# An aggregate copied out of PSUM whole, and spread to its block-diagonal form later and from SBUF

### Which function is being tuned?

```python
h = gelu(cond @ W0 + b0); h = gelu(h @ W1 + b1)
att = softmax(h @ W2 + b2)                               # 128 x 8
agg_w = einsum('bk,koi->boi', att, weight[..., 0])       # 128 x 32 x 32
agg_b = att @ bias_k
y = einsum('boi,bih->boh', agg_w, x) + agg_b[:, :, None]
out = x + y @ W_base.T + moe_lora(y, gate_W, A, B)       # top 2 of 8 experts, rank 8
```

### What was edited?

The aggregate is copied as it stands from its two banks to a new SBUF buffer `agg_c`, one bank by ScalarE and one by VectorE. Tiles 0 and 1 are spread from PSUM as before. Tiles 2 to 7 are spread from `agg_c` by both engines, after `y` of tile 1. Tiles 8 to 31 are spread from `agg_c` by ScalarE alone, a quarter in each of its steps 1 to 4. TensorE's first low half waits for the two copies; `mix(2)` waits for tiles 2 to 7, `mix(8)` for the rest. One more group of four steps stands outside the loops of TensorE and ScalarE.

```diff
-    FIRST, OTHERS = slice(0, 2), slice(2, TILES)
+    FIRST, SECOND, THIRD = slice(0, 2), slice(2, 8), slice(8, TILES)
...
+        agg_c = sb("agg_c", [P, 2, D])
...
-                src = ps[o * CH:(o + 1) * CH, 4:6, :].rearrange("p a n -> p (a n)") \
+                src = agg[o * CH:(o + 1) * CH].rearrange("p a n -> p (a n)") \
...
# ScalarE
-            spread(FIRST)
+            def spread(agg, tiles, each, done):
+                for o in each:
+                    for dst, src in agg_pieces(agg, o, tiles):
+                        nc.scalar.copy(dst, src).then_inc(done, 1)
+
+            spread(ps[:, 4:6], FIRST, (2, 3), agg_by_act)
...
             yhi(0, 0)
+            nc.scalar.copy(agg_c[:, 0], ps[:, 4]).then_inc(aggc_by_act, 1)
+            yhi(1, 1)
             w_row_sums(2)
             w_row_sums(3)
-            spread(OTHERS)
-            yhi(1, 1)
+            act.wait_ge(aggc_by_act, 1)
+            act.wait_ge(aggc_by_dve, 1)
+            spread(agg_c, SECOND, (2, 3), agg_by_act)
...
-            def step(t, k, first, last):
+            def step(t, k, first, last, third=None):
...
                 exp_gap(t, k)
+                if third is not None:
+                    spread(agg_c, THIRD, (third,), third_done)
                 if not last:
                     yhi(t + 2, k)
...
-                step(k, k, k == 0, False)
-            with act.Fori(1, GROUPS - 1) as g:
+                step(k, k, k == 0, False, k - 1 if k > 0 else None)
+            step(SLOTS, 0, False, False, OPB - 1)
+            for k in range(1, SLOTS):
+                step(SLOTS + k, k, False, False)
+            with act.Fori(2, GROUPS - 1) as g:
...
# VectorE
             ylo(0, 0)
-            spread(OTHERS)
+            nc.vector.tensor_copy(agg_c[:, 1], ps[:, 5]).then_inc(aggc_by_dve, 1)
             ylo(1, 1)
+            dve.wait_ge(aggc_by_act, 1)
+            dve.wait_ge(aggc_by_dve, 1)
+            spread(agg_c, SECOND)
...
# TensorE, step
                 if first:
                     sums()
                     turn_b()
-                    pe.wait_ge(agg_by_act, 4 * SPT)
-                    pe.wait_ge(agg_by_dve, 4 * SPT)
+                    pe.wait_ge(aggc_by_act, 1)
+                    pe.wait_ge(aggc_by_dve, 1)
...
                 base(t, k, out, cols, range(2, 3), lo_known=True)
+                if first:
+                    pe.wait_ge(agg_by_act, 4 * SPT)
+                    pe.wait_ge(agg_by_dve, 4 * SPT)
+                if third:
+                    pe.wait_ge(third_done, OPB * SPT)
                 mix(t + 2, (k + 2) % SLOTS, turn + (1 if k >= SLOTS - 2 else 0))
...
-            with pe.Fori(1, GROUPS - 1) as g:
+            for k in range(SLOTS):
+                step(SLOTS + k, k, 1, False, False, k == 2)
+            with pe.Fori(2, GROUPS - 1) as g:
```

More of the change, by code:

```diff
@@ L141, in adaln_moe_ffn_kernel @@
         aggT_ps, agg_by_act, agg_by_dve = sem("aggT_ps"), sem("agg_by_act"), sem("agg_by_dve")
+        aggc_by_act, aggc_by_dve, third_done = sem("aggc_by_act"), sem("aggc_by_dve"), sem("third_done")
         aggb_ps, aggb_ready = sem("aggb_ps"), sem("aggb_ready")
@@ L243, in _, with agg_pieces @@
             nc.gpsimd.tensor_copy(b_twice[:, :, 1], b_nat[:]).then_inc(b_copied, 1)
-        def agg_pieces(o, tiles):
+        def agg_pieces(agg, o, tiles):
             for s in range(SPT):
-                src = ps[o * CH:(o + 1) * CH, 4:6, :].rearrange("p a n -> p (a n)") \
+                src = agg[o * CH:(o + 1) * CH].rearrange("p a n -> p (a n)") \
                     .rearrange("p (j t s) -> p s t j", s=SPT, t=TILES)[:, s, tiles]
@@ L406, in _, with spread @@
             dve.wait_ge(aggT_ps, 1)
-            def spread(tiles):
+            def spread(agg, tiles):
                 for o in (0, 1):
-                    for dst, src in agg_pieces(o, tiles):
+                    for dst, src in agg_pieces(agg, o, tiles):
                         nc.vector.tensor_copy(dst, src).then_inc(agg_by_dve, 1)
-            spread(FIRST)
+            spread(ps[:, 4:6], FIRST)
             w_lo(2)
@@ L643, in sums, with step @@
                 last.then_inc(wsum_ps, 1)
-            def step(t, k, turn, first, peeled):
+            def step(t, k, turn, first, peeled, third=False):
                 if first:
```

### What did one profiled run look like?

The page is one execution under the profiler, slowest core; times in us unless marked ns, Lnnn a source line. Parts: engine busy times, 40 slices in busy tenths (PEclk is TensorE's granted clock), DMA queues, the critical chain, the costliest instruction groups (busy, mean ns, idle before and its releaser), DMA issues.

```text
span 174.9 us, 4017 instructions
## 1 busy us (share of the span) xinstructions
PE 164.1 (94%) x1251; PEld 159.4 (91%) x1251; DVE 151.5 (87%) x615; ACT 50.8 (29%) x139; POOL 5.9 (3%) x18
## 2 busy tenths in 40 slices
PE   6876699999999999999999999999999999999991
PEld 4665698999999999999999999999999999999980
DVE  6598879998888898998988898889989898898893
ACT  3489952122222222222221222222221222212210
POOL 7211000000000000000000000000000000000000
PEclk9999999999999999999999999999999999999997
DMA  2785002333332323342222343422333333331104
GB/s 61 230 194 135 4 0 62 120 124 122 120 120 107 109 90 120 120 122 109 109 88 114 120 120 120 118 85 105 117 114 120 120 120 104 93 111 54 64 0 180
DMA packets 15002, 18.55 MB, mean 106 GB/s; under 512 B 5673, under 2 KB 6313, under 8 KB 14993
## 3 DMA queue, kind: packets, MB, share of 16 engines
q1 hardware_dynamic: 14896, 18.45, 33.6%
q0 software_dynamic: 96, 0.00, 0.0%
HBM read 10.05 MB, written 8.39 MB: 105 GB/s over the span
## 4 chain that ended last, share of the span: by engine, by line
PE 78%; DVE 10%; ACT 6%; DMA 2%; SPq 2%; issue 1%; DVEq 0%; ACTq 0%
PE ps L605 53%; PE ps L594 14%; PE ps L615 4%; PE ps L616 4%; ACT agg_bd L296 3%; DMA mix_raw<-in_L_cond_weight_dram 2%; PE ps L621 2%; DVE xb L450 1%; DVE y_lo L423 1%; ACT w_copy L284 1%; DVE ga L439 1%; ACT y_hi L312 1%; DVE o_sb L479 1%; DVE o_sb L476 1%; SPq L173 1%
## 5 line engine op out<-in xcount | busy, mean ns | idle before, releaser
L605 PE MATMUL ps<-wT_hi,y_hi 128*128 128x328 f32 (+1 forms) x256 | 50.1, 317 | 2.6 <-ACT agg_bd L296 1.6
L605 PE MATMUL ps<-wT_hi,y_lo 128*128 128x328 f32 (+1 forms) x256 | 44.8, 297 | 0.0
L605 PE MATMUL ps<-wT_lo,y_hi 128*128 128x328 f32 (+1 forms) x256 | 44.8, 297 | 0.0
L605 PEld LDWEIGHTS ps<-wT_hi,y_hi 128*128 128x128 f32 x256 | 36.5, 190 | 3.4 <-ACT agg_bd L296 1.8
L605 PEld LDWEIGHTS ps<-wT_lo,y_hi 128*128 128x128 f32 x256 | 37.8, 188 | 0.0
L605 PEld LDWEIGHTS ps<-wT_hi,y_lo 128*128 128x128 f32 x256 | 37.7, 188 | 0.0
L594 PE MATMUL ps<-agg_bd,x_sb 128*128 (+1 forms) x256 | 33.6, 275 | 0.6 <-ACT agg_bd L296 0.6
L594 PEld LDWEIGHTS ps<-agg_bd,x_sb 128*128 128x128 f32 x256 | 31.2, 191 | 1.0 <-ACT agg_bd L296 1.0
L312 ACT ACTIVATE y_hi<-ps 128x512 fp32r<-128x512 f32 x32 | 19.1, 597 | 42.5 <-PE ps L594 42.5
L450 DVE SCALAR_TENSOR_TENSOR xb<-w_sum,agg_b,x_sb 128x512 f32<-128x512 f32 x32 | 23.8, 745 | 0.0
L423 DVE TENSOR_TENSOR y_lo<-ps,y_hi 128x512 fp32r<-128x512 f32 x32 | 21.9, 683 | 1.3 <-ACT y_hi L312 1.2
(11 more groups left out here) (96 smaller groups left out, 138.2 us busy)
## 6 DMA issues: line engine op xcount, KB each, us to landing
x_sb<-in_x_dram SPq DMA_DIRECT2D x32, 256.0 KB, 2.7
out_dram<-o_sb SPq DMA_DIRECT2D x31, 256.0 KB, 2.0
w_nat<-in_L_ffn_W_base_dram SPq DMA_DIRECT2D x4, 256.0 KB, 3.7
out_dram<-o_sb SPq DMA_DIRECT2D x2, 128.0 KB, 2.0
w_sb<-in_L_cond_W_dram SPq DMA_DIRECT2D x2, 64.0 KB, 2.2
mix_raw<-in_L_cond_weight_dram SPq DMA_DIRECT2D x4, 32.0 KB
ga_nat<-in_L_ffn_A_dram SPq DMA_DIRECT2D x1, 128.0 KB
b_nat<-in_L_ffn_B_dram SPq DMA_DIRECT2D x4, 32.0 KB, 3.9
```

The lines of the kernel that those rows point to most:

```text
L605: last = nc.tensor.matmul(out, y[:, k % 2, c], w[:, c, cols], start=(term == 0 and c == 0), stop=(term == 2 and c == C - 1))
```

### How long did it take before?

| | |
|---|---|
| median of three runs | 176.83 us (176.51 to 177.01) |
| profiled execution, its own time | 176.76 us |
| its span in the profile | 174.9 us |
| TensorE matmul busy | 164.1 us, 94% of the span |
| VectorE busy | 151.5 us, 87% |
| ScalarE busy | 50.8 us, 29% |
| GpSimd busy | 5.9 us, 3% |
| mean granted TensorE clock | 0.993 of full speed |

### Faster or slower?

Change in run time: -0.83%.

| | median, us | ratio to before, 95% interval |
|---|---|---|
| before, beside the first runs | 176.86 | |
| changed kernel, first runs (175.18 to 176.08) | 175.43 | 0.9917 [0.9899, 0.9935] |
| before, beside the experiments | 176.57 | |
| changed kernel, run again (174.85 to 175.60) | 175.31 | 0.9926 [0.9904, 0.9947] |

The change makes the kernel 1.43 us faster, and 1.26 us in the second set of runs. That execution took 175.51 us.

What follows compares the result with a forecast made beforehand. Two PSUM banks, held by ScalarE's large spreads, set the order around the change; from then on TensorE's chain alone, a step every 4.71 us. Sum: 176.83 less 1.9, plus 0.2, about 175.1 us; range 174.5 to 176.2.

Steps and rivals of the forecast that it cites:

- TensorE's 1.56 us of waiting: TensorE stands from 20.54 to 22.10 us until ScalarE's large spreads empty two PSUM banks; forecast to be won back.
- both waits: TensorE's 1.56 us before its banks, and its short waits behind B's copy and tile 0's gate chain; both won back.
- spreading tiles 2 to 7: ScalarE's eight pieces of 48 elements before B's copy: about 2.05 us, ending near 20.5 us.
- the shift: B's copy and the gate chain start 2.0 us earlier; about 1.9 us of this reaches the kernel's end.
- four pieces of 192 elements: ScalarE, steps 1 to 4, between exponential and y_hi: 0.5 us each; TensorE loses 0.0 to 0.4 us in all.
- VectorE's idle 13%: VectorE, busy 87% of the span, was taken to have about 0.6 us free a step.
- The way to the other side: Strided SBUF pieces take 0.9 us, VectorE's step outlasts TensorE's four times, about 180 us; slower by over 0.3%: chance 0.06.
- the forecast's own sum: Whole kernel: 176.83 us less 1.9 for the shift, plus 0.2 for TensorE's loss, about 175.1 us.

Runs made afterwards that it cites:

- That execution: Second profiled execution of the changed kernel, run again with no edit, its first spread beginning at 12.37 us; it took 175.51 us.

### Why was the prediction right, and which of its terms were off?

The forecast was 175.1 us, 1.7 us faster; measured were 175.43 us, 1.43 us faster. The main cause is the gate chain of tile 0: VectorE's choice and scaling of its experts, which by the order of the program stands behind ScalarE's copy of the transposed B. Before the change that copy stood behind eight spreads of 240 elements and started at 22.57 us; with the change it starts at 20.78, tile 0's gate on VectorE at 22.23 instead of 24.01, and step 2, from which on TensorE alone sets the pace, at 28.20 instead of 29.97. That is 1.8 us, of which 0.5 us is lost again in steps 4 to 6. From the start of B's copy to the gate it takes 1.44 us before the change and 1.45 after it.

- *Forecast: one copy on each engine frees the banks and TensorE's 1.56 us of waiting ends.* It ended, but its end alone was worth nothing that shows. With the banks freed just as early and only B's copy put back to 22.04 us, the gate began 0.52 us earlier than before the change, by the 0.53 us that B's copy was earlier, step 2 began 0.51 us earlier, and the kernel took 176.25 us against 176.57 (its pieces in steps 1 to 4, half as long, made nothing late). TensorE then stood further on, for B's low part and for the gate's output. The forecast put both waits into one shift without saying which of the two carries it. B's copy alone would not have been enough either, though no run shows this. In the changed kernel TensorE waits only 0.18 us for tile 0's experts (24.93), and `mix` ahead of step 2, which starts at 27.00 and takes 0.89 us in the chain of the later steps, leaves 0.31 us to 28.20. With the first low half at 22.10 instead of 20.39, 1.71 us later, an estimate from these rows puts step 2 at 28.20 + 1.71 - 0.18 - 0.31 = 29.4 us: about 0.5 of the 1.8 us. By that estimate the gain needed both.
- *Forecast: spreading tiles 2 to 7 takes 2.05 us on ScalarE, B's copy can start 2.0 us earlier, the shift is about 1.9 us.* The spread took 2.36 us, B's copy came 1.79 us earlier, and step 2 came 1.77 us earlier, or 1.86 counted from the first spread. The shift is right to 0.1 us, in part by luck: the spread was 0.3 us dearer than forecast and B's copy 0.2 us later, and the sum had taken 1.9 instead of 2.0 without giving a reason.
- *Forecast: four pieces of 192 elements take 2.0 us a step, y_lo comes 0.25 us later, and TensorE loses 0.0 to 0.4 us, put at 0.2.* This is the term that was mis-sized, at both its ends. The pieces took 2.21 to 2.27 us a step (0.56 each, not 0.5, which had been read off spreads from PSUM), and y_lo came 3.15 us after the exponential instead of 2.64, which is 0.51 us later. The room was smaller too: the forecast took VectorE's idle 13% for 0.6 us of free time a step. But where nothing holds it up VectorE's step lasts 4.36 us (`y_lo` at 31.59 and 35.95 in the kernel before), against TensorE's 4.70: 0.34 us. The idle share also holds the short gaps between dependent operations, which are part of the step's length and not to be had. So VectorE's step became 4.36 + 0.51 = 4.87 us, 0.17 longer than TensorE's. TensorE, which waits for VectorE's outputs, lost 0.49 us over steps 4 to 6, about 0.16 in each. With the pieces left out (tiles 8 to 31 then mixed with zeros) these steps took what they took before, and the kernel 174.94 us; with all sixteen pieces placed three to a step over five steps, and one in step 0, they did too, and the kernel took 174.84 us.
- *The way to the other side: strided pieces from SBUF of 0.9 us each, about 180 us.* The mechanism is the one that acted, and it acted at 0.56 us a piece.

With the loss at 0.5 instead of 0.2 us the forecast's own sum gives 176.8 - 1.9 + 0.5 = 175.4 us.

### What carries over to other kernels?

An engine's first wait is worth what the chain behind it gives back, not its own length, and where two chains meet both have to come earlier, as the estimate above has it for B's copy without the banks. Before counting a freed bank, follow the next thing the engine will need, here B's copy and the gate, and see whether that comes earlier too. When filler work is put into a steady step, compare its end with the moment at which the next engine needs what is queued behind it, and take the free time of that engine from the length of its unhindered step, not from its idle share. The limit is sharp: three pieces a step were free, four cost 0.16 us in each of three steps.

### What did the runs show of the hardware?

The spreads read elements 512 bytes apart and write them 16 bytes apart, in runs of eight. The view by tile gives their durations (ns, shortest, median and longest); the first fence is the kernel before, the second the one with three pieces a step, the third the one with tiles 2 to 19 spread early:

```profile
L296 ACT COPY agg_bd<-ps x16: 177/367/590, 12.3 to 21.5; 32x16 f32<-32x16 f32 x8, 32x240 f32<-32x240 f32 x8
L411 DVE COPY agg_bd<-ps x16: 174/367/586, 12.3 to 20.9; 32x16 f32<-32x16 f32 x8, 32x240 f32<-32x240 f32 x8
```

```profile
L349 ACT COPY agg_bd<-agg_c x16: 528/540/553, 23.4 to 46.8; 32x192 f32<-32x192 f32 x16
...
L423 DVE COPY agg_bd<-agg_c x8: 191/200/206, 18.0 to 19.6; 32x48 f32<-32x48 f32 x8
L298 ACT COPY agg_bd<-agg_c x8: 272/275/277, 18.3 to 20.4; 32x48 f32<-32x48 f32 x8
```

```profile
L421 DVE COPY agg_bd<-agg_c x8: 275/290/299, 17.9 to 20.1; 32x144 f32<-32x144 f32 x8
```

From PSUM both engines need about 1.8 ns for each further element: (590 - 177) / 224 and (586 - 174) / 224, from the longest and the shortest rows. From SBUF ScalarE still does: 275 ns for 48 elements and 540 for 192, or 1.84 ns. VectorE is twice as quick from there: 200 ns for 48 and 290 for 144, or 0.94 ns. So each element of the same strided piece is cheaper on VectorE once its source is in SBUF, and on ScalarE it is not. ScalarE's contiguous copies cost less than half of its strided ones for each element, in the changed kernel; the row of VectorE is contiguous too:

```profile
15.28 0.41 ACT L308 ACTIVATE wT_hi<-ps 128x288 fp32r<-128x288 f32 x1
15.58 0.59 ACT L314 ACTIVATE y_hi<-ps 128x512 fp32r<-128x512 f32 x1
...
15.72 0.46 DVE L427 TENSOR_TENSOR wT_lo<-ps,wT_hi 128x288 fp32r<-128x288 f32 x1 [0.35 <-ACT wT_hi L308]
```

For ScalarE that is (0.59 - 0.41) / 224, 0.8 ns an element; VectorE, with 0.69 us for the 512 columns of y_lo, needs (0.69 - 0.46) / 224, 1.0 ns. The Trainium skill (ScalarE: Activation LUTs, section What ACT_TABLE_LOAD costs) gives 0.833 ns an element for this engine; the contiguous rows agree, the strided ones take 2.2 times that. The Trainium skill (SBUF — State Buffer, section Door 1: The DMA port swizzle) says that an access which crosses into another 16-byte line pays a penalty. Every element here crosses, in reading and in writing. ScalarE's 1.84 ns would fit, but they are the same from PSUM, and no run tells the reading from the writing; VectorE's 0.94 ns from SBUF, no more than its contiguous 1.0, show no penalty.

TensorE's start differed between executions of the same instructions. Four transposes of the weights, in the kernel before and in the changed kernel's first profile:

```profile
8.21 0.60 PE L530 MATMUL ps<-ident,w_nat 128*128 128x128 f32 x4
```

```profile
8.23 1.05 PE L543 MATMUL ps<-ident,w_nat 128*128 128x128 f32 x4
```

The granted clock of the stretch from 8.0 to 10.7 us reads 1.00 in both, which is the 2.4 GHz level, although the rows differ so; TensorE had been running the same spins and small products since 1.50 us in both. The profile of the kernel without the pieces of tiles 8 to 31 has the slow rows too (1.05 us at 8.52); the other three profiles have 0.60 us near there. The runs do not show why.
